# A graph-attention kernel: the head's tail moves from GpSimd to VectorE, between the pairs of an unrolled step

### What does this kernel compute?

```python
hn  = maximum(layernorm(x), 0)                         # x: 6144 x 512
h   = einsum('ni,hif->hnf', hn, W)                     # 8 heads, 64 features
s1  = einsum('hnf,hf->hn', h, a1);  s2 = einsum('hnf,hf->hn', h, a2)
scores = leaky_relu(s1[:, :, None] + s2[:, None, :], 0.2)
att = softmax(where(adj > 0, scores, -9e15), axis=-1)
out = elu(concat_heads(einsum('hnm,hmf->hnf', att, h)))
return x + out
```

### What does the change do?

The tail of a head leaves GpSimd, which keeps the loads of x and the stores of the output. VectorE multiplies the banks with the coefficients as it takes them from PSUM (4 operations of two banks each, in place of 8 reductions), and does the rest of the tail one operation at a time at fixed pairs of the next step. ScalarE does the exponential and now also a ReLU of the same tile, at pair 12. The fill for rows without neighbours becomes an ELU of the mean row, made once in stage two, and added with a factor of 0 or 1. The loops of VectorE and ScalarE over 8 pairs are unrolled to the 24 pairs of a step; VectorE takes 7 of the 48 compares of a step (9 before), ScalarE 41 (39 before). The masks' places in the step move.

```diff
-        DVE_CMP = (1, 4, 7)
+        DVE_CMP = (3, 8, 11, 14, 17, 20, 23)
-        MASK_AT = (5, 7)
-        ACT_N = 2 * UG - len(DVE_CMP)
+        MASK_AT = (8, 10, 13, 16, 19, 22)
+        SUMS_AT, CLASSES_AT, WSUM_AT, INVERSE_AT, ATT_AT, EMPTY_AT, ELU_AT, ADD_AT = 1, 3, 4, 6, 7, 9, 15, 17
+        EXP_AT = 12
+        ACT_N = 2 * NU - len(DVE_CMP)
...
             def exponent(n):
                 act.wait_ge(att_ready, n)
-                nc.scalar.activation(attexp, attneg, ACT.Exp, bias=zero_col[:, 0:1]).then_inc(exp_ready, 1)
+                nc.scalar.activation(attexp, att, ACT.Exp, bias=zero_col[:, 0:1]).then_inc(exp_ready, 1)
+                nc.scalar.activation(attpos, att, ACT.Relu, bias=zero_col[:, 0:1]).then_inc(exp_ready, 1)
...
-                with act.Fori(0, G) as g:
-                    for k in range(UG):
-                        compare(s, g, k)
+                for k in range(NU):
+                    compare(s, k)
+                    if k == EXP_AT and before:
+                        exponent(s)
...
-                for t in range(BT):
...
-                    nc.vector.tensor_reduce(sums[:, t], bank[t][:, 0:2 * HALF].rearrange(
-                        "p (x l f) -> p x f l", x=2, l=2), AX.X, ALU.add).then_inc(sums_ready, 1)
+                for j in range(BT // 2):
...
+                    nc.vector.tensor_tensor(
+                        sums[:, 2 * j:2 * j + 2], banks[:, 2 * j:2 * j + 2, 0:2 * HALF].rearrange(
+                            "p t (x f) -> p t x f", x=2), factors, ALU.mult).then_inc(sums_ready, 1)
+            def add_classes(n):
...
+                nc.vector.tensor_tensor(sums[:, :, 0, :], sums[:, :, 0, :], sums[:, :, 1, :], ALU.add).then_inc(
+                    classes_added, 1)
+            def add_halves(n):
...
+                nc.vector.tensor_tensor(wsum, sums[:, :, 0, 0:FE], sums[:, :, 0, FE:HALF], ALU.add).then_inc(
+                    wsum_ready, 1)
...
+                nc.vector.scalar_tensor_tensor(out=filled, in0=wsum[:, :, F], scalar=0.0, in1=wsum[:, :, F],
+                                               op0=ALU.is_equal, op1=ALU.add).then_inc(filled_ready, 1)
+                nc.vector.tensor_scalar(empty, wsum[:, :, F], 0.0, None, ALU.is_equal).then_inc(filled_ready, 1)
...
+                nc.vector.reciprocal(inverse, filled).then_inc(inverse_ready, 1)
+            def divide(n):
...
+                nc.vector.tensor_tensor(att, wsum[:, :, 0:F], inverse[:, :, None].broadcast_to([P, BT, F]),
+                                        ALU.mult).then_inc(att_ready, 1)
+            def add_empty(n):
...
+                nc.vector.scalar_tensor_tensor(
+                    out=tile, in0=empty_out.rearrange("p h f -> p (h f)"), scalar=empty[:, bass.ds(head_of(n), 1)],
+                    in1=tile, op0=ALU.mult, op1=ALU.add).then_inc(empty_added, 1)
+            def elu(n):
...
+                nc.vector.scalar_tensor_tensor(out=attpos, in0=attexp, scalar=1.0, in1=attpos, op0=ALU.min,
+                                               op1=ALU.add).then_inc(elu_ready, 1)
+            def add_head(n):
...
+                nc.vector.scalar_tensor_tensor(out=cols, in0=attpos, scalar=-1.0, in1=cols, op0=ALU.add,
+                                               op1=ALU.add).then_inc(head_added, 1)
...
-                with dve.Fori(1, G) as g:
-                    for k in range(UG):
-                        pair(s, g, k)
-                        if masks and k in MASK_AT:
-                            next_mask(s, g, MASK_AT.index(k))
+                for k in range(NU):
+                    pair(s, k)
+                    if masks and k in MASK_AT:
+                        next_mask(s, MASK_AT.index(k))
+                    if before:
+                        if k == SUMS_AT:
+                            take_sums(s - 1)
...
+                        if k == ADD_AT:
+                            add_head(s - 1)
...
-                    pe.wait_ge(sums_ready, 8 * s + t + 1)
+                    pe.wait_ge(sums_ready, BT // 2 * s + t // 2 + 1)
...
-                nc.gpsimd.tensor_tensor(sums_flat, sums_flat, coef[...], ALU.mult)
-                nc.gpsimd.tensor_tensor(wsum, sums[:, :, 0, :], sums[:, :, 1, :], ALU.add)
...
-                nc.gpsimd.tensor_tensor(cols, cols, att, ALU.add).then_inc(pool_steps, 1)
+            def store(b):
+                pool.wait_ge(head_added, H * (b + 1))
```

More of the change, by code:

```diff
@@ L60, in gat_kernel @@
     PI = 6
+    HALF = 2 * FE
     s1t_dram = nc.dram_tensor("s1t_dram", (H, N), f32).ap()
@@ L106, in gat_kernel @@
         c32, ring_at = carve(arena, ring_at, (RING, BN // 2), i32, 4)
-        sums, ring_at = carve(arena, ring_at, (BT, 2, FE), f32, 4)
+        sums, ring_at = carve(arena, ring_at, (BT, 2, HALF), f32, 4)
         assert ring_at <= AT_BYTES // 2 + NT * H * FE * 4
@@ L119, in gat_kernel @@
         coef = sb("coef", [P, H, NT, 2], f32)
-        h_sum = sb("h_sum", [P, H, FE], f32)
+        empty_out = sb("empty_out", [P, H, F], f32)
         em = sb("em", [P, NT, H], f32)
@@ L147, in gat_kernel @@
         s1t_sb, at = carve(scratch, at, (H, P), f32, 4)
+        mean_row, at = carve(scratch, at, (HF,), f32, 4)
+        mean_exp, at = carve(scratch, at, (HF,), f32, 4)
+        mean_pos, at = carve(scratch, at, (HF,), f32, 4)
         assert at <= ones_at
@@ L158, in gat_kernel @@
         wsum, at4 = carve(scratch, at4, (BT, FE), f32, 4)
-        fill, at4 = carve(scratch, at4, (BT, FE), f32, 4)
         att, at4 = carve(scratch, at4, (BT, F), f32, 4)
-        attneg, at4 = carve(scratch, at4, (BT, F), f32, 4)
+        attpos, at4 = carve(scratch, at4, (BT, F), f32, 4)
         attexp, at4 = carve(scratch, at4, (BT, F), f32, 4)
         empty, at4 = carve(scratch, at4, (BT,), f32, 4)
+        filled, at4 = carve(scratch, at4, (BT,), f32, 4)
         inverse, at4 = carve(scratch, at4, (BT,), f32, 4)
@@ L172, in gat_kernel @@
         m2p, m2, h_bound, cscale = (small[:, 24 + 8 * i:32 + 8 * i] for i in range(4))
-        bank = [ctx.enter_context(nc.psum_tensor(f"bank{i}", [P, 512], f32)) for i in range(8)]
-        HALF = 2 * FE
+        banks = ctx.enter_context(nc.psum_tensor("banks", [P, 8, 512], f32))
+        bank = [banks[:, i, :] for i in range(8)]
         passed = {kind: sem(f"passed_{kind}") for kind in ("sp", "act", "pe", "dve", "pool")}
@@ L515, in gat_kernel @@
             steps2 = sem2("steps2")
+            mean_ready = sem2("mean_ready")
+            mean_acts = sem2("mean_acts")
             block = c2.enter_context(nc.Block())
@@ L563, in _ @@
                                      bias=zero_col[:, 0:1]).then_inc(exps, 1)
+                act.wait_ge(mean_ready, 1)
+                nc.scalar.activation(mean_exp, mean_row, ACT.Exp, bias=zero_col[:, 0:1]).then_inc(mean_acts, 1)
+                nc.scalar.activation(mean_pos, mean_row, ACT.Relu, bias=zero_col[:, 0:1]).then_inc(mean_acts, 1)
             @block.vector
@@ L606, in _ @@
                 dve.wait_ge(sums_psum, 1)
-                nc.vector.memset(h_sum[:, :, F:FE], float(N))
-                nc.vector.tensor_copy(h_sum[:, :, 0:F], bank[0][:, :].rearrange("p (h f) -> p h f", f=F))
+                nc.vector.tensor_scalar(mean_row, bank[0][:, :], 1.0 / N, None, ALU.mult).then_inc(mean_ready, 1)
+                dve.wait_ge(mean_acts, 2)
+                step(nc.vector.scalar_tensor_tensor(out=mean_pos, in0=mean_exp, scalar=1.0, in1=mean_pos,
+                                                    op0=ALU.min, op1=ALU.add))
+                nc.vector.tensor_scalar(empty_out.rearrange("p h f -> p (h f)"), mean_pos, -1.0, None, ALU.add)
         s1_ready = sem("s1_ready")
@@ L749, in gat_kernel @@
         sums_ready = sem("sums_ready")
-        sums_taken = sem("sums_taken")
+        classes_added = sem("classes_added")
         wsum_ready = sem("wsum_ready")
+        filled_ready = sem("filled_ready")
         inverse_ready = sem("inverse_ready")
@@ L754, in gat_kernel @@
         exp_ready = sem("exp_ready")
-        pool_steps = sem("pool_steps")
+        empty_added = sem("empty_added")
+        elu_ready = sem("elu_ready")
+        head_added = sem("head_added")
         res_loaded = sem("res_loaded")
@@ L766, in gat_kernel @@
         assert FIRST + LAST <= RING
-        MASK_AT = (5, 7)
-        ACT_N = 2 * UG - len(DVE_CMP)
+        MASK_AT = (8, 10, 13, 16, 19, 22)
+        SUMS_AT, CLASSES_AT, WSUM_AT, INVERSE_AT, ATT_AT, EMPTY_AT, ELU_AT, ADD_AT = 1, 3, 4, 6, 7, 9, 15, 17
+        EXP_AT = 12
+        ACT_N = 2 * NU - len(DVE_CMP)
+        assert len(MASK_AT) == NAC
         def act_count(k):
@@ L828, in _, with compare @@
         def _(act):
-            def compare(s, g, k):
-                act.wait_ge(c_ready, NU * s + UG * g + k + 1)
+            def compare(s, k):
+                act.wait_ge(c_ready, NU * s + k + 1)
                 for e in range(2):
@@ L836, in compare, with step @@
```

(175 more changed lines are left out.)

### What did one profiled run look like?

One profiled execution on the slowest core, in us unless ns is written; L12 is line 12 of the kernel. 1 busy time (PEld: TensorE's weight loads), 2 busy tenths in 40 slices (PEclk: granted clock), 3 DMA queues, 4 the chain that ended last, 5 costly groups with the idle time before them and its releaser, 6 DMA issues.

```text
span 2959.3 us, 103476 instructions
## 1 busy us (share of the span) xinstructions
PE 2475.4 (84%) x37842; PEld 2343.5 (79%) x37842; DVE 2622.8 (89%) x3772; ACT 2156.8 (73%) x2126; POOL 943.0 (32%) x622
## 2 busy tenths in 40 slices
PE   7995009889888988988988899898898889998995
PEld 4553009889888988988988899898888889988995
DVE  4444979999999999999999999999999999999996
ACT  3332348878788787877878877787787878888884
POOL 1222742232324323233232332323233232332324
PEclk9998559999999999999999999999999999999998
DMA  5554575554547545556554664555565554333222
GB/s 167 188 185 123 180 220 177 153 146 143 152 143 216 141 145 150 154 169 173 143 152 143 163 192 142 155 153 148 140 210 147 147 152 113 110 96 89 67 76 64
DMA packets 389992, 438.44 MB, mean 148 GB/s; under 512 B 164720, under 2 KB 337136, under 8 KB 389616
## 3 DMA queue, kind: packets, MB, share of 16 engines
q1 hardware_dynamic: 382704, 407.22, 47.8%
q0 software_dynamic: 6912, 25.17, 2.3%
HBM read 356.25 MB, written 38.34 MB: 133 GB/s over the span
## 4 chain that ended last, share of the span: by engine, by line
PE 47%; DVE 24%; issue 11%; DVEq 4%; ACT 2%; DMA 1%; POOL 0%; ACTq 0%; SPq 0%; POOLq 0%
PE bank L960 47%; DVE arena L882 6%; DVE arena L888 5%; DVE arena L867 5%; DVE arena L901 3%; ACT arena L835 2%; DVEq L882 2%; DVE scratch L648 2%; DVE mask L200 1%; DVE scratch L682 1%; DMA arena<-parts_dram 1%; DVE adj_bytes L648 1%; DVEq L867 0%; DVEq L879 0%; DMA arena<-s1t_dram 0%
## 5 line engine op out<-in xcount | busy, mean ns | idle before, releaser
L960 PE MATMUL bank<-arena 128*128 128x130 f16 x36864 | 2230.2, 223 | 429.3 <-DVE arena L888 279.7
L960 PEld LDWEIGHTS bank<-arena 128*128 128x128 fp8e5 x36864 | 2204.8, 99 | 456.1 <-issue 455.7
L835 ACT ACTIVATE arena<-arena,neg_s 128x1024 int8 (+1 forms) x1872 | 1986.7, 1140 | 492.8 <-DVE arena L888 477.6
L882 DVE SCALAR_TENSOR_TENSOR arena<-arena,pattern 128x512 int32<-128x512 int32 x1152 | 961.2, 834 | 136.3 <-PE bank L960 116.5
L888 DVE SCALAR_TENSOR_TENSOR arena<-arena 128x512 int32<-128x512 int32 x1152 | 896.1, 778 | 0.0
L867 DVE TENSOR_SCALAR arena<-arena,neg_s 128x1024 uint8 (+1 forms) x432 | 442.0, 1023 | 0.0
L1055 POOL TENSOR_TENSOR scratch<-scratch 128x512 f32<-128x512 f32 x48 | 82.2, 1712 | 900.0 <-ACT scratch L842 899.9
L1020 POOL TENSOR_TENSOR arena<-arena,coef 128x1040 f32<-128x1040 f32 x48 | 134.6, 2804 | 453.3 <-DVE arena L901 453.3
L484 PE MATMUL bank<-scratch 128*128 128x512 f32 x384 | 209.9, 638 | 0.0
L200 DVE TENSOR_SCALAR mask<-adj_bytes 128x1024 int32 (+1 forms) x285 | 192.2, 692 | 2.7 <-DMA adj_bytes<-in_adj 1.0
L1046 POOL TENSOR_TENSOR scratch<-scratch 128x512 f32<-128x512 f32 x48 | 69.0, 1437 | 339.4 <-DVE scratch L907 339.4
(11 more groups left out here) (76 smaller groups left out, 739.9 us busy)
## 6 DMA issues: line engine op xcount, KB each, us to landing
arena<-parts_dram SPq DMA_DIRECT2D x288, 520.0 KB, 3.8
adj_bytes<-in_adj SPq DMA_DIRECT2D x285, 512.0 KB, 5.0
arena<-s1t_dram SPq DMA_DIRECT2D x48, 512.0 KB, 4.1
parts_dram<-scratch SPq DMA_DIRECT2D x16, 1040.0 KB, 4.8
scratch<-in_x SPq DMA_DIRECT2D x24, 512.0 KB, 5.3
scratch<-in_x POOLq DMA_DIRECT2D x24, 512.0 KB, 6.8
out<-scratch POOLq DMA_DIRECT2D x24, 512.0 KB, 5.6
parts_dram<-adj_bytes SPq DMA_DIRECT2D x8, 1040.0 KB, 4.8
```

The source lines that it names most:

```text
L835: nc.scalar.activation(cmps[:, k % RING, :, e], s1b[:, bass.ds(s & 1, 1), :].rearrange("p a n -> p (a n)"), ACT.Sign, bias=neg_s2[:, bass. ...
L882: nc.vector.scalar_tensor_tensor(out=b32[:, slot, :], in0=cmp32[:, slot, :], scalar=pattern32[:, bass.ds((UG * g + k) * H + (s & (H - 1)), ...
L960: last = nc.tensor.matmul(bank[t][:, which * HALF:(which + 1) * HALF], of[:, k % RING, t * P:(t + 1) * P, e], parts[:, k // CH, k % CH, e, ...
```

### What were the times without the change?

| what | value |
|---|---|
| median of 3 runs | 2958.23 us |
| the profiled execution's own span | 2959.3 us |
| busy in the span: TensorE, VectorE, ScalarE, GpSimd | 2475.4, 2622.8, 2156.8, 943.0 us |
| chain that ended last, by engine | PE 47%, DVE 24%, issue 11%, DVEq 4% |
| ScalarE's compares of the last stage (L835) | 1872 (39 in a step), 1986.7 us |
| reciprocal of VectorE (L907), once in a step | 499.5 us (first) to 2939.2 us (last) |
| busy in 1502.06 to 1553.23 us (one step): PE, DVE, ACT, POOL | 46.87, 51.07, 41.92, 16.19 us |
| busy in 2500 to 2551 us (no masks): PE, DVE, ACT, POOL | 45.86, 46.57, 42.73, 16.19 us |

### What was expected?

The prediction took TensorE to set the end after the change: 2958 less 98 (steps with masks), 5 (steps without) and 6 (last tail), about 2850 us, range 2795 to 2915, with a chance of 0.89 of faster.

### Faster or slower?

The edit saved 3.5% of the run time.

The changed kernel takes 2854.1 us (2847.7 to 2855.9), the kernel before 2957.3 us: the ratio is 0.9652, with a 95% interval of 0.9636 to 0.9667. It is 103 us faster.

The account below looks back on a forecast made before the run.

Parts of the forecast that it names:

- VectorE pays some 8 us of lengthening in a step: Of VectorE's 51.07 us in one step about 43 are undisturbed work; some 8 us are the price of GpSimd's 16.19 us tail.
- VectorE's work after the change is 46 us in a step: VectorE loses the lengthening and two compares, gains some 4.6 us of tail; sums fall to about 2.5: 46 us a step.
- ScalarE's work rises to 44.8 us in a step: ScalarE's compares go from 41.4 to 43.5 us in a step, plus 1.3 us for exponential and ReLU.
- TensorE sets the end, and its idle of about 6 us at the loop's return stays: TensorE's 1536 matmuls need 89 us per two steps; return idle and some 3 us of slower matmuls stay, VectorE waits go.
- Two steps with masks fall to 100 us, 2.5 us for a step, 98 us in all: Two steps fall from 105.2 to 100 us; 39 steps with masks give 2.5 us each, about 98 us.
- Steps without masks give 0.5 us each: The nine steps without masks, already at 50 us, give 0.5 us each, 5 us in the sum.
- The last tail gives 6 us: The last tail, at the kernel's end, gives some 6 us.
- The rival, that the long unrolled bodies make VectorE and ScalarE idle at each return: 6 us idle on top of 46, rings too short: step 53 us, kernel about 2990 us; chance of slower 0.07.

### Why the prediction came out right, and where a term was mis-sized

The main cause of the 103 us is that GpSimd no longer works beside VectorE. In the kernel before, GpSimd's 16 us of tail in a step (one head for 1024 nodes) lengthened VectorE's own operations: its two bitwise operations had means of 834 and 778 ns and its compare 1023 ns, and after the change 746, 684 and 750 ns. With GpSimd's tail alone cut to 8 or 16 values per operation, in the kernel before, the time was 2787.0 us in place of 2959.2; with the changed kernel's GpSimd given work of the old size that nobody waits for, it was 3073.0 us in place of 2854.1. Both directions show the same cause.

How the two engines meet is to be seen in one place of the trace before. GpSimd's multiplication ran from 1538.73 to 1541.54 us; VectorE's bitwise operation, which alone takes 0.75 us, ran from 1539.67 to 1542.09, and so ended 0.55 us behind GpSimd's end. That looks like an operation that waited for the other to finish and then ran. All 46 of GpSimd's multiplications that fell beside VectorE's pairs show the same two neighbours: an operation that begins about 0.3 us into the multiplication takes its usual 0.68 us, and the next one takes 2.41 to 2.42 us.

```profile
1539.07 0.68 DVE L888 SCALAR_TENSOR_TENSOR arena<-arena 128x512 int32<-128x512 int32 x1
```

The Trainium skill, page "SBUF — State Buffer", sections "Who interferes with whom" and "Summary: rules for kernel authors", says that VectorE and GpSimd share one pair of ports, that an operation of VectorE with two SBUF inputs contends with a GpSimd operation that reads SBUF, and that the later one is blocked until the first is done. For the long one the trace agrees, with the 0.55 us; for the one that began at 1539.07, inside the same multiplication, it does not. Added up over a step of this kernel the lengthening was 6.8 us.

The points of the prediction, one by one:

- *VectorE pays some 8 us of lengthening in a step.* Right in kind, a little high: 328 us over 48 steps, 6.8 us.
- *VectorE's work after the change is 46 us in a step.* Right: in every second step VectorE works without a gap, and such a step took 46.12 us.
- *ScalarE's work rises to 44.8 us in a step.* Right: over 36 steps it was busy for 1602.5 us, 44.5 us in a step. Its share of the chain that ended last rose from 2% to 17%.
- *TensorE sets the end, and its idle of about 6 us at the loop's return stays.* The idle stays (5.68 us in the trace after). That TensorE alone sets the end was too simple. The buffers between the engines hold four pairs, so TensorE's idle stops VectorE too, for about 8 us in every second step (80.2 us from 1000 to 2000 us, over ten such steps), and in the other step VectorE's 46.12 us, longer than TensorE's 768 matmuls of 0.058 us (44.5 us), set the pace. It was so before the change: the step in which VectorE is never idle took 51.2 us, the other 54.1. The first fell to 46.1, the second stayed at 54.8, so the gain of the steps with masks came where VectorE, not TensorE, set the pace. With VectorE's six large tail operations cut to 8 values the changed kernel took 2818.4 us: 36 us of its time hang on VectorE's tail.
- *Two steps with masks fall to 100 us, 2.5 us for a step, 98 us in all.* They fell from 105.2 to 100.9 us, 2.2 us for a step. TensorE's waits for VectorE from 1000 to 2000 us fell by 36 us, and its own idle marked issue grew by 12, its waits for a load of `parts` by 2. The new idle is in the middle of some pairs of steps (one of 3.17 us), near where the old kernel waited for VectorE; what causes it was not tested.
- *Steps without masks give 0.5 us each.* This is the term that was most mis-sized: two of them fell from 99.6 to 94.8 us, 2.4 us for a step. The prediction took 50 us to be near TensorE's limit. But those steps held waits for the lengthened VectorE as well (7.2 us in four such steps, one wait of 2.11 us), and without them two steps of TensorE run through in 90.65 us with one idle of 4.2.
- *The last tail gives 6 us.* It gave 7.0 us (27.0 to 20.0).

That the sum came out at 2850 us against 2854.1 is partly luck, because two errors cancel: the 36 steps with masks between the compared returns gave 78 us (90 by the prediction's 2.5), while the ten last steps gave 19 and not some 7 (one of 2.5 and nine of 0.5).

*The rival, that the long unrolled bodies make VectorE and ScalarE idle at each return,* did not happen: VectorE's step of 46.12 us without a gap includes a return of its loop, and of ScalarE's idle of 119.8 us from 1000 to 2000 us 118.0 are waits for VectorE. With the unrolled loops, the new split of compares and the masks' places but GpSimd's tail left in place, the kernel took 2923.7 us, 35 us less than before, which is no cost.

What stays open: the changed kernel with VectorE's tail cut took 2818.4 us, the old one with GpSimd's tail cut 2787.0 us, though both have almost nothing of the tail. They differ in the split of the compares, the sums and the unrolled loops, and these were not taken apart. In the two profiled executions the gap is 17 us (2800.5 and 2783.5); the runs of the first spread from 2800.5 to 2825.2. That TensorE's idle at its loop's return belongs to the return was not tried with another length of the loop.

### What carries over to other kernels?

Before giving work to an idle GpSimd, compare the mean of VectorE's operations when GpSimd rests and when it works; even work that nobody waits for can slow the engine beside it. Here 16 us of tail on GpSimd cost VectorE 6.8 us a step, some 40% of the tail's length, and the tail as operations of VectorE took about 5 (253 us busy over 48 steps, with the coefficients applied in the sums and a ReLU left to ScalarE). Where three engines pass a ring of a few slots, one engine's idle stops the others too, so that taking work off one of them returns only part of its length.

### What did the runs show of the hardware?

- VectorE's operations with two inputs in SBUF and its byte compares are lengthened by GpSimd's operations; ScalarE's compares are not: their mean is 1140 ns with GpSimd busy and 1139 ns without.
- GpSimd pays as well: its multiplication of 128x1040 took 2.81 us beside VectorE in the middle of the run (the median of 48), and 1.93 us at the end, when VectorE was idle; the other engines were idle then too.
- VectorE is not held for the whole of GpSimd's record. Beside a GpSimd operation with one input, of 1.70 us in the record, a bitwise operation of VectorE that alone takes 0.68 us took 1.09 us and ended before it:

```profile
1503.70 1.70 POOL L1051 TENSOR_SCALAR scratch<-scratch 128x512 f32<-128x512 f32 x1 [0.20 <-POOL scratch L1046]
1503.97 1.09 DVE L888 SCALAR_TENSOR_TENSOR arena<-arena 128x512 int32<-128x512 int32 x1
```

- Small operations of GpSimd did not lengthen VectorE's: with 8 or 16 values per operation GpSimd was still busy 6.9 us in a step, and VectorE's means were 744 and 683 ns, those of a silent GpSimd. So the cost goes with the data that GpSimd moves and not with its time in the record. A single row does not show this: a bitwise operation that began 0.33 us into GpSimd's operation of 16 values took its usual 0.68 us, but so did the one that began 0.34 us into the multiplication of 2.81 us. The records of GpSimd are rough. By the sections of the Trainium skill named above the later operation waits for the whole of the earlier one; for these cases the measurement decides.
